# Post-norm decoder layer on one core: zero products ahead of the first projection, pair 0's scores ahead of its last two tiles, and the self-attention's output projection in split one-pass products

## The diff under test

Three things. (1) The zeroing of `xwo` moves to the head of GpSimd's list, and TensorE multiplies these zeros with themselves eleven times, 128x128 each, into bank 7, before it waits for the first loads; nothing reads the products. The load into `xwo` now waits for them too. (2) Only six of the eight query and key tiles come before the steps; in step -1 pair 0's scores come first and the last two tiles behind them, the eighth in bank 5 once VectorE has emptied it. GpSimd's re-ordering copy of the cross-attention's weights, which waits for their load, moves behind the masked keys of pairs 0 and 1. (3) The self-attention's output projection takes split operands: GpSimd splits its weights once into two float32r parts, ScalarE writes the high part of each pair's transposed head outputs, VectorE subtracts it from the PSUM value for the low part, and TensorE adds six float32r products (three for each half of the contraction) where there were two float32 products.

```diff
-        ot = sbA("ot", [P, 2, 2, P])
+        ot = sbA("ot", [P, 2, 2, 2, P], F32R)
+        wo_r = sbA("wo_r", [P, 2, 2, D], F32R)
...
+        def p0_bank(n):
+
+            return n if n < 7 else 5
+
...
-                copy((QT, KT)[w][:, gr, 512 * hf:512 * hf + 512], bank[:, n, :]).then_inc(s, 1)
+                copy((QT, KT)[w][:, gr, 512 * hf:512 * hf + 512], bank[:, p0_bank(n), :]).then_inc(s, 1)
...
             sp.wait_ge(xwo_zero, 1)
+            sp.wait_ge(p0_unused, 1)
...
+            g.memset(xwo[:], 0.0).then_inc(xwo_zero, 1)
             g.memset(half[:, 0:1], -0.5)
...
-            g.memset(xwo[:], 0.0).then_inc(xwo_zero, 1)
...
-            pool.wait_ge(ld_xw, 16)
-            g.tensor_copy(xwp[:].rearrange("p w (g d e) -> p (w g) d e", e=2, d=XD),
-                          xw[:, 0:4].rearrange("p w (g e d) -> p (w g) d e", e=2, d=XD)).then_inc(xw_ready, 1)
...
+                if n == -1:
+                    paired_weights()
+                if n == 0:
+                    pool.wait_ge(ld_xn, 32)
+                    link(g.tensor_copy(wo_r[:, 0], wo[:]))
+                    g.tensor_tensor(wo_r[:, 1], wo[:], wo_r[:, 0].bitcast(F32), ALU.subtract).then_inc(wo_ready, 1)
...
+            def paired_weights():
+                pool.wait_ge(ld_xw, 16)
+                g.tensor_copy(xwp[:].rearrange("p w (g d e) -> p (w g) d e", e=2, d=XD),
+                              xw[:, 0:4].rearrange("p w (g e d) -> p (w g) d e", e=2, d=XD)).then_inc(xw_ready, 1)
...
-                    a.copy(ot[:, (n - 1) % 2].rearrange("p c t -> p (c t)"), bank[:, 5, 0:D]).then_inc(a_ot, 1)
+                    a.copy(ot[:, (n - 1) % 2, 0].rearrange("p c t -> p (c t)"), bank[:, 5, 0:D]).then_inc(a_ot, 1)
...
+                if n == -1:
+                    evac_phase0(ve, lambda o, i: v.tensor_copy(o, i), p0_dve, 7, 8)
+                if valid(k, n, -1, NPAIR):
+                    low_rows(n - 1)
...
-            evac_phase0(ve, lambda o, i: v.tensor_copy(o, i), p0_dve, 1, 8)
+            evac_phase0(ve, lambda o, i: v.tensor_copy(o, i), p0_dve, 1, 7)
             ve.wait_ge(ld_xn, 32)
+
+            def low_rows(n):
+                ve.wait_ge(a_ot, done(n))
+                part = ot[:, n % 2].rearrange("p h c t -> p h (c t)")
+                v.tensor_tensor(part[:, 1], bank[:, 5, 0:D], part[:, 0].bitcast(F32), ALU.subtract).then_inc(a_otl, 1)
...
-            for n in range(8):
-                hf, w, gr = n // 4, n // 2 % 2, n % 2
-                pe.wait_ge(ld_w[w], 16)
-                pe.wait_ge(ld_x[hf], 16)
-                for c in range(2):
-                    last = mm(bank[:, n, :], wqkv[:, w, c, P * gr:P * gr + P], xT[:, c, 512 * hf:512 * hf + 512],
-                              start=c == 0, stop=c == 1)
-                last.then_inc(p0_mm, 1)
+            pe.wait_ge(xwo_zero, 1)
+            for _ in range(11):
+                last = mm(bank[:, 7, 0:P], xwo[:], xwo[:], start=True, stop=True)
+            last.then_inc(p0_unused, 1)
+
+            def queries_keys(first, end):
+                for n in range(first, end):
+                    hf, w, gr = n // 4, n // 2 % 2, n % 2
+                    pe.wait_ge(ld_w[w], 16)
+                    pe.wait_ge(ld_x[hf], 16)
+                    if n == 7:
+                        pe.wait_ge(p0_dve, 3)
+                    for c in range(2):
+                        last = mm(bank[:, p0_bank(n), :], wqkv[:, w, c, P * gr:P * gr + P], xT[:, c, 512 * hf:512 * hf + 512],
+                                  start=c == 0, stop=c == 1)
+                    last.then_inc(p0_mm, 1)
+
+            queries_keys(0, 6)
...
+                    if n == -1:
+                        queries_keys(6, 8)
...
-                    wait_free(pe, a_ot, n - 1, 1)
+                    wait_free(pe, a_otl, n - 1, 1)
...
-                    pe.wait_ge(a_ot, done(n - 2))
+                    pe.wait_ge(wo_ready, 1)
+                    pe.wait_ge(a_otl, done(n - 2))
                     pe.wait_ge(a_on, done(min(n - 1, NPAIR - 1)))
-                    for c in range(2):
-                        last = mm(bank[:, y_bank(n - 2), 0:D], ot[:, u, c, :], wo[:, c, :], start=c == 0, stop=c == 1)
+                    parts = [(c, op, wp) for c in range(2) for op, wp in ((0, 0), (0, 1), (1, 0))]
+                    for i, (c, op, wp) in enumerate(parts):
+                        last = mm(bank[:, y_bank(n - 2), 0:D], ot[:, u, op, c, :], wo_r[:, wp, c, :], start=i == 0, stop=i == 5)
                     last.then_inc(a_y, 1)
                 if valid(k, n, 1, NPAIR):
-                    if n < 0:
-                        pe.wait_ge(p0_dve, 4)
...
-                    pe.wait_ge(a_ot, done(NPAIR - 1))
+                    pe.wait_ge(a_otl, done(NPAIR - 1))
```

More of the change, by code:

```diff
@@ L135, in build @@
         ld_xw, xw_ready, ld_pre, xwo_zero, ld_xwo = sem("ld_xw"), sem("xw_ready"), sem("ld_pre"), sem("xwo_zero"), sem("ld_xwo")
-        vbd_zero = sem("vbd_zero")
+        vbd_zero, p0_unused = sem("vbd_zero"), sem("p0_unused")
         p0_mm, p0_act, p0_dve = sem("p0_mm"), sem("p0_act"), sem("p0_dve")
@@ L141, in build @@
         a_on, a_t, a_ot, a_y = sem("a_on"), sem("a_t"), sem("a_ot"), sem("a_y")
+        a_otl, wo_ready = sem("a_otl"), sem("wo_ready")
         bn_done = sem("bn_done")
```

## The program it belongs to

```python
x = _layernorm(x + _L0_attn_ref(x, Wq, Wk, Wv, Wo))           # 16 heads of 16, 64 keys
x = _layernorm(x + _L0_xattn_ref(x, ctx, ...))                # 8 heads of 8, rotary, 256 x 256 scores
x = _layernorm(x + _L0_ffn_ref(x, ...))                       # 8 experts, top 2, and a shared one

def _L0_attn_ref(x, Wq, Wk, Wv, Wo):
    q, k, v = x @ Wq.T, x @ Wk.T, x @ Wv.T                    # split into 16 heads
    attn = softmax(einsum('bhqd,bhkd->bhqk', q, k) / sqrt(16))
    out = einsum('bhqk,bhkd->bhqd', attn, v)
    return out @ Wo.T                                         # the output projection
```

## The kernel as it stood

| | |
|---|---|
| median of 3 runs | 292.44 us (290.5 to 293.99) |
| profiled execution, its own time | 290.06 us |
| its span | 288.3 us |
| PE (TensorE matmul) busy | 271.2 us, 94% |
| DVE (VectorE) busy | 204.8 us, 71% |
| ACT (ScalarE) busy | 156.7 us, 54% |
| POOL (GpSimd) busy | 143.4 us, 50% |
| chain that ended last | PE 78%, POOL 6%, DVE 6%, issue 4%, ACT 3%, DMA 2% |
| mean granted TensorE clock | 0.995 |

### Profiler output for the unedited kernel

One profiled execution on the slowest core, in us unless ns is written; L12 is line 12 of the kernel. 1 busy time (PEld: TensorE's weight loads), 2 busy tenths in 40 slices (PEclk: granted clock), 3 DMA queues, 4 the chain that ended last, 5 costly groups with the idle time before them and its releaser, 6 DMA issues.

```text
span 288.3 us, 6452 instructions
## 1 busy us (share of the span) xinstructions
PE 271.2 (94%) x2364; PEld 186.2 (65%) x2364; DVE 204.8 (71%) x443; ACT 156.7 (54%) x325; POOL 143.4 (50%) x230
## 2 busy tenths in 40 slices
PE   1997979999999999999999999999999999999992
PEld 0444867877655555555555555555787888888992
DVE  7815758886698788888888999734685463677554
ACT  1013845664437878787888979755734313232231
POOL 8027726875387837377778829610733070113004
PEclk9999999999999999999999999999999999999997
DMA  6975900034404323333323210000432003222102
GB/s 227 324 146 141 360 22 3 3 121 156 124 7 158 121 83 123 93 115 97 108 85 120 81 54 3 1 3 0 148 75 61 16 0 113 74 71 74 39 0 73
DMA packets 19618, 26.11 MB, mean 91 GB/s; under 512 B 3300, under 2 KB 13844, under 8 KB 19588
## 3 DMA queue, kind: packets, MB, share of 16 engines
q1 hardware_dynamic: 19588, 25.71, 28.9%
HBM read 20.11 MB, written 5.42 MB: 89 GB/s over the span
## 4 chain that ended last, share of the span: by engine, by line
PE 78%; POOL 6%; DVE 6%; issue 4%; ACT 3%; DMA 2%; POOLq 0%; SPq 0%; DVEq 0%; ACTq 0%
PE bank L1106 11%; PE bank L1220 8%; PE bank L1278 7%; PE bank L1342 7%; PE bank L1288 7%; PE bank L1232 7%; PE bank L1015 6%; PE bank L1125 3%; PE bank L1030 3%; PE bank L1040 3%; PE bank L1078 2%; PE bank L1064 2%; PE bank L1171 2%; PE bank L1053 2%; DMA a_xT<-in_xT 2%
## 5 line engine op out<-in xcount | busy, mean ns | idle before, releaser
L817 DVE TENSOR_REDUCE b_nmax<-bank 128x2 fp32r<-128x512 f32 x128 | 81.8, 682 | 13.9 <-PE bank L1220 13.6
L619 ACT ACTIVATE b_px<-bank 128x512 f32<-128x512 f32 x128 | 71.9, 595 | 26.7 <-PE bank L1232 25.8
L1232 PE MATMUL bank<-b_qs,b_kmx 64*128 64x256 f32 x256 | 51.2, 318 | 0.4
L1220 PE MATMUL bank<-b_kmx,b_qs 64*128 64x512 f32 x128 | 48.2, 450 | 0.2
L1106 PE MATMUL bank<-b_px,b_vst 128*32 128x256 f32 x512 | 40.9, 391 | 0.0
L1232 PEld LDWEIGHTS bank<-b_qs,b_kmx 64*128 64x128 f32 x256 | 32.9, 184 | 6.2 <-ACT b_px L619 3.8
L1220 PEld LDWEIGHTS bank<-b_kmx,b_qs 64*128 64x128 f32 x128 | 22.9, 184 | 16.2 <-issue 8.1
L1342 PE MATMUL bank<-b_w_hi,b_kmx 128*128 128x256 f32 x144 | 27.1, 286 | 0.0
L704 ACT CAST b_kmx<-b_hilo 128x512 fp32r<-128x512 f32 (+1 forms) x20 | 11.5, 577 | 25.8 <-DVE b_hilo L894 25.8
L1278 PE MATMUL bank<-b_hT,b_w_hi 128*128 128x512 f32 (+1 forms) x80 | 23.7, 380 | 0.0
L1342 PEld LDWEIGHTS bank<-b_w_hi,b_kmx 128*128 128x128 f32 x144 | 22.8, 188 | 1.2 <-issue 0.2
(11 more groups left out here) (144 smaller groups left out, 565.6 us busy)
## 6 DMA issues: line engine op xcount, KB each, us to landing
xscr<-b_hilo SPq DMA_DIRECT2D x8, 512.0 KB, 2.7
b_cx<-wrows SPq DMA_DIRECT2D x16, 256.0 KB, 3.3
b_qs<-xscr SPq DMA_DIRECT2D x24, 128.0 KB, 2.8
b_kmx<-xscr SPq DMA_DIRECT2D x48, 64.0 KB, 2.5
w_raw<-in_wgu SPq DMA_DIRECT2D x9, 256.0 KB, 4.2
w_raw<-in_wdn SPq DMA_DIRECT2D x9, 128.0 KB, 4.3
a_xT<-in_xT SPq DMA_DIRECT2D x2, 512.0 KB, 5.4
b_x<-in_x SPq DMA_DIRECT2D x1, 1024.0 KB, 10.1
```

The lines of the kernel that those rows point to most:

```text
L619: a.activation(px[:, tb // 4, S2_HEAD[tb % 4]].rearrange("p c q -> p (c q)"), bank[:, 5 + tb % 2, :], ACT.Exp, scale=float(XD) ** -0.5).th ...
L817: v.tensor_reduce(nmax[:, (k + 1) % 2, c, 4 * gr + 2 * hp:4 * gr + 2 * hp + 2], bank[:, s1_bank(8 * (m + 1) + t), :].rearrange("p (h k) -> ...
L1220: mm(bank[:, s1_bank(8 * b + t), :], qs[r, b % NSLOT, gr, P * c:P * c + P], kmx[r, b % NSLOT, gr].rearrange("p e k -> p (e k)"), start=Tru ...
L1232: last = mm(bank[:, 5 + tb % 2, D * c:D * c + D], kmx[r, s, gr, j % 2, P * c:P * c + P], qs[r, s, gr, :], start=True, stop=True, skip_grou ...
```

## Forecast, written ahead of the run

TensorE was taken to bound the start and the self-attention steps. Clock 2.6 + order 1.8 - overrun 0.3 + output projection 1.0 - 1.3 = 3.8 us off 292.4, nearly all surviving: 288.6 us, range 286.3 to 291.4.

## On the chip

Change in run time: -0.83%.

The changed kernel takes 288.66 us against 292.38 us (medians of 20 executions each). The ratio to the original, 0.9917 (95% interval 0.989 to 0.9945), leaves out executions that were over 1.5% above the fastest of the same kernel, as some of the original were: 2.4 us less, 1.6 to 3.2. The profiled execution took 287.85 us, its span is 285.7 us (288.3 before).

A forecast was written before the change was run, and what follows sets the result against it.

The forecast's parts named there:

- the outcome held most likely: Whole kernel: faster by over 1%, chance 0.66; within 1% had 0.29, slower by over 1% 0.05.
- The clock: Start: eleven zero products fill TensorE's idle time, so the fast clock comes at 7.1 us; about 2.6 us saved.
- The wait for VectorE at pair 1's scores: Start: pair 0's scores ahead of the last two projection tiles cover VectorE's maximum and subtraction; the 1.8 us wait goes.
- GpSimd's copy: Start: the copy that waits for a load now stands behind the masked keys, which must be ready at about 16.6 us.
- The start as a whole: Start: clock 2.6 us plus order 1.8 us, less 0.3 us for an overrun of the zero products.
- The overrun: Start: zero products running beyond 6.26 us, where real products began before, may cost 0.3 us.
- The split output projection: Self-attention: six one-pass products save 0.17 us per pair, about 1.0 us in all; VectorE's extra subtraction costs 1.3 us.
- two places: Self-attention: TensorE waits for the residual sum at the first normalised pair and at the last one, 0.8 us.
- Survival downstream: After the self-attention: nearly all of the 3.8 us should survive, as the chain downstream is TensorE's.
- The strongest way to the other side: Zero products fail and overrun by 0.9 us, the moved wait returns later, eight 0.41 us subtractions are exposed: 296.6 us.

## Afterwards

### Why the prediction was right in its total and not in its terms

**The main cause.** The changed kernel is 2.4 us faster (1.6 to 3.2) because its start became shorter: the second pair's scores (pair 1, counted from 0) start at 21.87 instead of 27.10 us, a lead of 5.2 us in the traces, some 0.7 of it by the chance arrival of a load. Of this lead 1.8 us were lost again to the split output projection by the time the cross-attention began, and 0.9 us behind that. With the output projection alone put back to two float32 products the kernel took 286.1 us, a ratio of 0.9842 to the original, and its lead of 4.7 us at pair 1's scores was still 4.7 us when the cross-attention began. Forecast were 288.6 us, 3.8 us less than before. The median came out at 288.66, the ratio at 2.4 us less. That the median was met to a tenth is luck: the start gained 1.1 us more than forecast, the output projection lost some 2 us more, and the outcome held most likely, faster by over 1%, is not what the ratio shows.

**The clock: zero products bring its rise forward (forecast 2.6 us).** Right in kind. In the original, TensorE's products ran at 1.2 GHz from 6.26 to 12.34 us, seven records of some 0.87 us where later ones take 0.43. In the changed kernel the first real product at 5.54 us already ran at 2.4 GHz, behind 4.5 us of zero products, where the forecast had the rise at 7.1 us. The Trainium skill, "TensorE: Matmul & The Clock Gate", section "What's actually happening", gives the levels 1.2 GHz for an idle array and 2.4 GHz for a busy one; this trace agrees, with records and loads (0.33 to 0.19 us) getting shorter after some microseconds of work. The clock column of the profile reads 1.00 in the original's first 12 us, so it was the lengths of the loads that showed the level. How much this is worth differs between executions. The seven records cost 3.0 us in the trace of the original. With the zero products alone removed, pair 1's scores came only 1.8 us later, since there the clock rose 3.3 us after the first product and not 6.1. And with the zero products in place but the old output projection, it rose only 5.7 us after the first zero product, behind the first real ones, and 0.5 us of the lead was gone.

**The wait for VectorE at pair 1's scores (forecast 1.8 us) and GpSimd's copy (named, not priced).** The parts don't add up one by one, as the sum assumed. With the zero products but the old order on all engines, pair 1's scores started at 27.19 us, no earlier than in the original, and the kernel was 1.0% slower than it: GpSimd waited until 20.35 us for a load, for a copy that nobody needed yet, and the masked keys stood behind it. With only that copy moved they started at 24.17 us, behind the same wait of 1.8 us for VectorE. With the moved scores as well they started at 21.87 us. So the copy's move is worth 3.0 us on top of the zero products, and TensorE's own order 2.3 us on top of that. The loads landed later in the middle one of these three traces: its projection tiles ran 0.8 us behind the first one's and some 0.5 us behind the last one's, so with equal loads the copy would count for up to 0.8 us more and the order for its 1.8 us. The forecast said that GpSimd's masked keys would be ready just when six tiles are through, and they were; but it credited the clock with time that only the copy's move set free. In whole executions the order counts for more than its wait: with it alone put back, the ratio to the original was 1.0052 instead of 0.9917, and nine of ten executions had a mean granted clock of 0.993 or less. The original itself had 0.991 or less in seven of the nineteen executions measured beside most of these runs, and the changed kernel in none of twenty, which may be why the medians lie 3.7 us apart; no run shows that this is the same wait's doing.

**The start as a whole (forecast 4.1 us, with 0.3 off for zero products that overrun the first load) was 5.2 us.** The terms in the two traces are 0.7 (first real product at 5.54 instead of 6.26 us) + 3.0 (clock) + 1.8 (wait) - 0.5 (a wait for the key weights, which the forecast left out) = 5.0 of the 5.2 us. The first of them is chance and not the change: nothing about that load was changed, and in the eight traces it let TensorE start at times from 5.42 to 6.33 us. The overrun was about as forecast: the real products follow the zeros without a pause at 5.54 us, and at 5.83 where the clock rose later, and without the zeros they started at 5.42. That is 0.1 to 0.4 us.

**The split output projection (forecast minus 0.3 us: 1.0 won, 1.3 lost) is the step that failed.** It lost 1.8 us up to the cross-attention. The products did get shorter, 0.71 instead of 0.87 us a pair in the chain, but TensorE stands at the next wait all the earlier. The probabilities times values reuse the PSUM bank of the residual sum and so wait for it, and the new 0.42 us subtraction stands ahead of that sum in VectorE's list. The forecast had let it show at two places and put 0.5 us on the rest; it showed in every middle step, 6.33 us long instead of 6.00, and TensorE's waits for the residual sum rose from 0.6 us in one to 2.7 us in six. What was overlooked is that before, the sum had been ready just in time: it ended 0.15 us ahead of the products that wait for it. That the place costs and not the length was shown by moving the same subtraction behind the sum and its statistics: steps of 6.00 us, and a lead of 5.4 us instead of 3.4 when the cross-attention begins. It didn't show a step shorter than 6.00 us, for there too the sum ends 0.14 us ahead of those products (47.91 and 48.05 us): the 0.16 us saved on the products are not to be had while VectorE's sum comes no sooner.

**Survival downstream (forecast: nearly all).** The lead fell from 3.4 to 2.5 us between the start of the cross-attention and the first down product of the feed-forward. Two waits that the original doesn't have account for it: 0.5 us at 76 us, where the last pair's output projection waits for the new subtraction, and 0.4 us at 167 us for the DMA of the maxima rows. The first is the split's too, which makes its loss 2.3 us in all. Without the split it is absent, and the lead fell from 4.7 to 3.6 us with 0.8 us of the second. The second wait stands in the traces of all seven kernels that were changed, 0.3 to 1.7 us, also in those that began the cross-attention no earlier than the original, so an earlier start is not its cause. SyncE issues the maxima rows behind the ten transfers of the next pair. Before (start us, us):

```profile
161.21 1.97 SPq L365 DMA_DIRECT2D b_qs<-xscr  x3
...
167.69 0.64 SPq L378 DMA_DIRECT2D b_qs<-b_mrow  x1
```

After:

```profile
158.11 2.48 SPq L372 DMA_DIRECT2D b_qs<-xscr  x3
...
165.11 6.87 SPq L385 DMA_DIRECT2D b_qs<-b_mrow  x2
```

From the first of these transfers to the maxima rows it took 6.5 us in the original, 7.0 in the changed kernel, and 6.9 to 7.8 in the others, and the longer it took, the longer TensorE waited (0.3 us at 6.9, 0.8 at 7.5, 1.7 at 7.8). Why issuing them took longer stays open; no run took it apart.

**The strongest way to the other side** was that the zero products don't help, and that the subtractions of all eight pairs are exposed: 296.6 us. The zero products helped, and moving the scores took the wait for VectorE away. The subtraction was indeed exposed in every middle step, though at 0.33 us a step and not at its full length. What made kernels slower than the original in the experiments was another thing: a wait of TensorE, in both cases followed by a fall of its clock.

### What to carry to other kernels

Before inserting an instruction into an in-order list, look at what stands behind it there and who waits for that: 0.42 us ahead of a sum that was just in time lengthened every middle step by 0.33 us, and the same instruction behind the sum cost these steps nothing. Look at the last step by itself: there the later place made TensorE wait 1.55 us. Operations that wait for late loads belong behind those that others wait for. Filling idle time ahead of the first loads with products of zeros paid here only once the next engine in the chain could keep up with the earlier start: with GpSimd's copy in its old place the same zeros won nothing (27.19 against 27.10 us).

### What the runs showed of the hardware

A wait of TensorE of 1.5 us or more was in several traces followed by a fall of the granted clock to 0.50: behind 1.55 us at 75 us (about ten microseconds long), behind 1.7 us at 167 us and 1.8 us at 24 us, each within 1 to 2 us of the wait's end, and towards the end of a wait of 2.8 us at 22 us. It is no rule that a wait of this size does it: the 1.6 us wait for the first normalised pair stands in every kernel and was followed by a fall in one profiled execution (0.50 in the window from 40 to 42 us) and not in the others, and the 1.8 us wait of the original at 25 us was followed by none. The runs didn't settle what decides it. The Trainium skill, "TensorE: Matmul & The Clock Gate", section "HAM oscillation — how this bites in real kernels", describes such falls behind waits for DMA; here they came behind waits for VectorE and GpSimd as well. A wait's price can thus be more than its own length. With the 1.55 us wait, five of ten executions had a mean granted clock of 0.986 or less; with the wait cut to 0.53 us the clock stayed at 1.00 for the next ninety microseconds in the profiled execution, and the other three had 0.997 or more. Four executions make this likely and don't prove it.
